# A four-layer graph network on one core: the first dummies, the first transposes and the first weight transfer rearranged

## The chip, the core and the metric

The kernel runs on one core of a Trainium2 chip. The metric is the device time of one execution in microseconds (us), the median of several runs. The program is written by hand: each engine has its own list of instructions, and semaphores order them. `ev("name")` makes or finds a semaphore.

## The reference, cut to what matters

```python
edge_index = jnp.stack([src, dst])          # 1536 edges over 96 nodes
h = jnp.maximum(_layernorm(x, axis=-1), 0.0)  # x is 96 x 1024, float32
x = x + _L0_gnn_ref(h, ...)   # q, k, v = h @ w.T + b, then a second 1024 x 1024 projection of each,
                              # masked attention of 16 heads over the graph, and the projection wo
h = jnp.maximum(_layernorm(x, axis=-1), 0.0)
x = x + _L1_gnn_ref(h, ...)   # a sparse 1024 x 1024 product built from the edges
h = jnp.maximum(_layernorm(x, axis=-1), 0.0)
x = x + _L2_gnn_ref(h, ...)   # W (1024 x 1024), then a normalized sum over the graph
h = jnp.maximum(_layernorm(x, axis=-1), 0.0)
x = x + _L3_gnn_ref(h, ...)   # W1 (1024 x 256), relu, W2 (256 x 1024), each with the graph sum
return x
```

## The kernel before, in words

The weights are eight 1024 x 1024 matrices and two smaller ones, 34 chunks of 1 MB. A chunk holds two k tiles (TPC = 2) of 128 rows by 1024 columns. SyncE loads x first and then the chunks, in the order of use, into the seven slots of `raw`; from the eighth chunk on it first waits until the slot's old chunk has been used (`whole_used`, `lo_done`). Each slot has a semaphore in `raw_in`, which `wait_raw` waits for.

The six matrices q, k, iq, ik, v, iv are multiplied by `weights_stay`: for each k tile and each of eight output tiles, two halves of 64 columns of the weights are loaded into TensorE, and 96 columns of the transposed activations stream through. Each such float32 product shows in the trace as two weight loads and two matmuls, so one chunk is 64 matmul records. The last layers' matrices are split into two parts by ScalarE (L350) and VectorE (L458) first.

The start of the kernel is what the change touches:

- TensorE waits for five constants of GpSimd (`consts`), of which the fourth is the identity `ident`, and then runs WARM_UP = 12 dummy products of `ident` with itself (`keep_busy`, L744), whose output is never read.
- VectorE sets constants, waits for x, takes the row statistics in two halves (`bn`, L482) and joins them (`aggregate`, L486). Then it casts the column numbers `iota_i` to float (`iota`, L505) and writes the centred and clipped first half of x into `u` (L514). ScalarE takes the root (L364), VectorE its reciprocal (L490), and `a_s` is the identity scaled by it (L513). The second half of `u` follows.
- TensorE multiplies columns of `u` by `a_s`, which transposes and scales at once: eight k tiles of 96 columns of h, four each in PSUM banks 2 and 3 (`pair_of_halves`, L749; output `ps`, event `tr_h`).
- VectorE copies bank 2 to `h_t[:, 0:4]` (L522). ScalarE waits for that copy and copies bank 3 to `h_t[:, 4:8]` (L377).
- TensorE waits for the first copy and multiplies the first chunk of q. Three bfloat16 products of `coef` and `erow` follow, which put cell numbers into banks 5 to 7 for VectorE, then the second chunk of q, and, after the second copy, the rest. The outputs of q are in banks 0 and 1.

All matmuls are recorded by one helper and have the line L675, so they are told apart by their tiles.

Of the kernel before, what the change touches and what calls it, by code (L numbers as in the profile page):

```python
# [19 lines left out]
N = 96  # L20
# [19 lines left out]
CPL = KT // TPC  # L40
# [9 lines left out]
LOADS = WHOLE + PARTED  # L50
# [1 line left out]
SPLIT_RING = 5  # L52


WARM_UP = 12
KEEP_BUSY = (3, 6, 4)
ROWS = N + 1

# [1 line left out]
def gnn_kernel(nc, x, weights, bias_t, bias_rows, b1_row, edge_cols, edge_w, edge_rows, type_w, out):  # L60
    f32, f32r, bf16, i32 = (mybir.dt.float32, mybir.dt.float32r, mybir.dt.bfloat16, mybir.dt.int32)
    ALU = mybir.AluOpType
    ACT = mybir.ActivationFunctionType
# [3 lines left out]
    with ctx:  # L67
        def sb(name, shape, dt=f32):
            return ctx.enter_context(nc.sbuf_tensor(name, shape, dt))
# [5 lines left out]
        raw = sb("raw", [P, RAW_RING, CW])  # L75
# [7 lines left out]
        h_t = sb("h_t", [P, KT, N])  # L83
# [7 lines left out]
        u = sb("u", [N, D])  # L91
# [39 lines left out]
        iota_i = sb("iota_i", [P, N], i32)  # L131
        iota = sb("iota", [P, N])
        ident = sb("ident", [P, P])
        ones = sb("ones", [P, N])
# [27 lines left out]
        ps = ctx.enter_context(nc.psum_tensor("ps", [P, 8, HALF], f32))  # L162
# [18 lines left out]
        def part_of(kt):  # L181
            return next(i for i, (_, a, b) in enumerate(PARTS) if a <= kt * P < b)

        def part_ps(i):
            bank, a, b = PARTS[i]
            return ps[0:N, bank, 0:b - a]


        raw_in = [sem(f"raw_in{i}") for i in range(RAW_RING)]
# [4 lines left out]
        consts = sem("consts")  # L194
        S = {}

        def ev(name):

            if name not in S:
                S[name] = sem(name)  # L200
            return S[name]
# [4 lines left out]
        def raw_slot(c):  # L206
            return LOADS.index(c) % RAW_RING

        def wait_raw(eng, c):
            eng.wait_ge(raw_in[raw_slot(c)], 16 * (LOADS.index(c) // RAW_RING + 1))  # L210
# [11 lines left out]
        def stored(c):  # L222

            name, i = c
            return NCHUNK - 2 + ["W1", "W2"].index(name) if name in ("W1", "W2") else STORED.index(name) * CPL + i

        def columns(tile):

            return slice(0, CW) if tile is None else slice(tile * D, (tile + 1) * D)
# [6 lines left out]
        @block.sync  # L236
        def _(sp_):
            sp_.dma_start(xa[0:N, :], x).then_inc(ev("x_in"), 16)
            for n, c in enumerate(LOADS):
                if n >= RAW_RING:  # L240
                    old = LOADS[n - RAW_RING]
                    if old in WHOLE:
                        sp_.wait_ge(whole_used, WHOLE.index(old) + 1)
                    else:
                        sp_.wait_ge(lo_done, TPC * (split_index(old) + 1))
                sp_.dma_start(raw[:, raw_slot(c), :], weights[stored(c)]).then_inc(raw_in[raw_slot(c)], 16)
                if c == ("iq", 1):
                    sp_.wait_ge(ev("x_parts"), 1)
                    for r in (0, 32):
                        sp_.dma_start(b_rows[r:r + 4, :], bias_rows).then_inc(ev("b_in"), 16)  # L250
                    sp_.dma_start(b_rows[DH:DH + 1, :], bias_rows[2:3, :]).then_inc(ev("b_in"), 16)
            sp_.wait_ge(ev("result"), 2)
            sp_.dma_start(out[:, MID:D], xa[0:N, MID:D]).then_inc(ev("stored0"), 16)
            sp_.wait_ge(ev("stored0"), 16)
# [76 lines left out]
        def _(act):  # L331
# [34 lines left out]
            def centred_part(i, key):  # L366
# [5 lines left out]
            root(0)  # L372
            act.wait_ge(ev("row_in"), 16)
            act.activation(erow, erow_i, ACT.Copy).then_inc(ev("erow"), 1)
            act.wait_ge(ev("tr_h"), 2)
            act.wait_ge(ev("h_t"), 1)
            act.activation(h_t[:, 4:8, :], ps[:, 3, 0:4 * N].rearrange("p (k n) -> p k n", k=4),  # L377
                           ACT.Copy).then_inc(ev("h_t"), 1)

            act.wait_ge(ev("neg_abs"), 1)  # L380
            act.activation(spb[:], spa[:], ACT.Exp).then_inc(ev("sp_exp"), 1)
# [12 lines left out]
            for b in range(4):  # L394
                act.wait_ge(ev("row_max"), b + 1)
                for k in range(4):
                    h = 4 * b + k
                    last = act.activation(probs[:, h, :], probs[:, h, :], ACT.Exp, bias=nmx[:, h:h + 1], scale=-1.0,  # L398
                                          accum_out=sm[:, h:h + 1])
# [33 lines left out]
            for k in range(2):  # L433
                s = slice(k * P, (k + 1) * P)
# [8 lines left out]
        def _(dve):  # L443
# [3 lines left out]
            def link(ins):  # L447

                chain[0] += 1
                ins.then_inc(done, 1)  # L450
                dve.wait_ge(done, chain[0])
# [45 lines left out]
            dve.memset(thirds[:, DH:DH + 1], 1.0).then_inc(ev("thirds"), 1)  # L497
            link(dve.memset(coef[:], 1.0))
            dve.memset(coef[0:1, :], float(N)).then_inc(ev("coef"), 1)
            dve.wait_ge(ev("x_in"), 16)  # L500
            link(bn(0, 0, xa[0:N, 0:HALF]))
            link(bn(0, 1, xa[0:N, HALF:D]))
            aggregate(0, 2)
            dve.wait_ge(consts, 1)
            link(dve.tensor_copy(iota[:], iota_i[:]))  # L505

            dve.wait_ge(ev("mv0"), 1)
            for hf in range(2):
                s = slice(hf * HALF, (hf + 1) * HALF)
# [8 lines left out]
                                  ALU.is_equal).then_inc(ev("onehots"), 1)  # L518


            dve.wait_ge(ev("tr_h"), 1)
            dve.tensor_copy(h_t[:, 0:4, :], ps[:, 2, 0:4 * N].rearrange("p (k n) -> p k n", k=4)).then_inc(ev("h_t"), 1)  # L522
            dve.wait_ge(ev("ecol_in"), 16)
            dve.tensor_copy(ecol[:], ecol_i[:]).then_inc(ev("ecol_f"), 1)
            dve.wait_ge(ev("ecol_f"), 1)
# [12 lines left out]
            for c in range(EC):  # L538
                s = slice(P * c, P * c + P)
# [133 lines left out]
        def _(pe):  # L673
            def mm(o, l, r, start, stop, shared=False):
                return pe.matmul(o, l, r, start=start, stop=stop, skip_group_check=shared)  # L675
# [13 lines left out]
            def weights_stay(name, ci, z):  # L689

                c = (name, ci)
                wait_raw(pe, c)
                w = raw[:, raw_slot(c), :].rearrange("p (t n) -> p t n", t=TPC)

                def columns_of(ot, t):

                    kt = TPC * ci + t
                    for half in range(2):
                        r = slice(DH * half, DH * half + DH)
                        o = ot * P + DH * half  # L700
                        last = mm(ps[r, 2 * y_slot[name] + ot // 4, ot % 4 * N:ot % 4 * N + N], w[:, t, o:o + DH],
                                  z[:, kt, :], kt == 0 and ot % 4 == 0, kt == KT - 1, shared=True)
                    return last

                if ci < CPL - 1:
                    for t in range(TPC):
                        for ot in range(KT):
                            last = columns_of(ot, t)
                else:
                    for ot in range(KT):  # L710
                        for t in range(TPC):
                            last = columns_of(ot, t)
                        if ot == KT // 2 - 1:
                            last.then_inc(ev(f"{name}_low"), 1)
                last.then_inc(whole_used, 1)
# [28 lines left out]
            def keep_busy(n):  # L744

                for _ in range(n):
                    mm(ps[:, 6, 0:P], ident[:], ident[:], True, True)

            def pair_of_halves(bank, k, rows, kt):  # L749

                for half in range(2):
                    r = slice(DH * half, DH * half + DH)
                    c0 = kt * P + DH * half
                    last = mm(ps[r, bank, k * N:(k + 1) * N], rows[:, c0:c0 + DH], a_s[:], True, True)
                return last

            pe.wait_ge(consts, 5)
            keep_busy(WARM_UP)

            pe.wait_ge(ev("scale0"), 1)  # L760
            for b in range(2):
                pe.wait_ge(ev("h0"), b + 1)
                for k in range(4):
                    kt = 4 * b + k
                    last = pair_of_halves(2 + b, k, u, kt)
                last.then_inc(ev("tr_h"), 1)


            pe.wait_ge(ev("h_t"), 1)
            weights_stay("q", 0, h_t)  # L770

            pe.wait_ge(ev("coef"), 1)
            pe.wait_ge(ev("erow"), 1)
            for b in range(3):
                last = mm(ps[:, 5 + b, :], coef[:], erow[:, b * HALF:(b + 1) * HALF], True, True)
            last.then_inc(ev("cells"), 1)
            weights_stay("q", 1, h_t)
            pe.wait_ge(ev("h_t"), 2)
            for ci in range(2, CPL):
                weights_stay("q", ci, h_t)  # L780
            for ci in range(CPL):
                weights_stay("k", ci, h_t)
# [3 lines left out]
            for c in range(EC):  # L786
                last = mm(ps[0:N, 5, 0:2 * N], src_oh[:, c, 0, :], dst_oh[:, c, :, :].rearrange("p a n -> p (a n)"),
                          c == 0, c == EC - 1)
            last.then_inc(ev("graph_mm"), 1)
            for c in range(EC):  # L790
                for i in range(3):
                    last = mm(ps[0:N, 6, 0:N], dst_oh[:, c, 0, :], src_oh[:, c, 1 + i, :],
                              c == 0 and i == 0, c == EC - 1 and i == 2)
# [25 lines left out]
            for pair in range(2):  # L819
                for k in range(4):  # L820
                    for odd in range(2):
                        kt = 4 * pair + k
                        r = slice(DH * odd, DH * odd + DH)
                        last = mm(ps[0:N, 4 + 2 * pair + odd, k * N:(k + 1) * N], q2t[r, kt, :], k2t[r, kt, :], True, True)
# [100 lines left out]
            for kt in range(KT):  # L925
# [4 lines left out]
                s = slice(kt * MID, (kt + 1) * MID)  # L930
# [3 lines left out]
                last = mm(ps[0:N, 3, 0:MID], lo_z[:, kt, :], hi, False, kt == KT - 1)  # L934
# [8 lines left out]
            for n, (_, a, b) in enumerate(PARTS):  # L943
# [4 lines left out]
                for t in range(TPC):  # L948
                    pe.wait_ge(ev("ag_l"), t + 1)
                    last = mm(part_ps(n), zl[:, t, :], hi[:, t, a:b], False, t == TPC - 1, shared=True)  # L950
# [36 lines left out]
```

## Time and profile before

| | |
|---|---|
| time, median of 3 runs | 131.03 us (130.9 to 131.19) |
| the profiled execution's own time | 131.44 us |
| its span, first to last instruction | 129.7 us |
| TensorE busy with matmuls | 121.1 us, 93% |
| TensorE busy with weight loads | 111.4 us, 86% |
| VectorE, ScalarE, GpSimd busy | 72.0, 47.1, 24.7 us |
| moved by DMA | 36.83 MB, mean 284 GB/s |

PE is TensorE's matmul side and PEld its weight loads; DVE is VectorE, ACT ScalarE, POOL GpSimd and SP SyncE; a q behind a name is that engine's queue of instructions that only issue. Times of the trace are counted from the span's start. A matmul's record reaches beyond the start of the next, since matmuls are pipelined. Idle time in square brackets is that just before a group, with what ended it. "Issue" stands for idle time that ended on nothing that the profile shows.

### The profile page before, as it was taken

What the parts mean: (1) busy time and instruction counts of PE and PEld (TensorE: products, weight loads), DVE (VectorE), ACT (ScalarE), POOL (GpSimd) and SP (SyncE); (2) the same over time, 40 slices, a digit from 0 to 9 for tenths busy, and PEclk for the clock granted to TensorE, in tenths of its full rate; (3) what the DMA queues carried; (4) which work ended last, traced back from release to release, by engine and by line L of the source; (5) the groups of instructions that cost most, each with busy time, mean ns of one, the idle gap of its engine ahead of it and who ended that gap; (6) DMA issues with size and microseconds to landing.
All of it is one profiled execution on the core that took longest, in us unless ns stands there. A gap on an engine that the chain in (4) does not pass through costs nothing.

```text
span 129.7 us, 4501 instructions
## 1 busy us (share of the span) xinstructions
PE 121.1 (93%) x2037; PEld 111.4 (86%) x2037; DVE 72.0 (55%) x146; ACT 47.1 (36%) x89; POOL 24.7 (19%) x55
## 2 busy tenths in 40 slices
PE   3989999979999999999899999999998899999990
PEld 3987998979998999999799999988786788788970
DVE  2678999702231060131942658669946699447741
ACT  4176700000007000000592569567931499007110
POOL 5038899600077000000054000000000000000000
PEclk9999999999999999999999999999999999999999
DMA  4999999999999999999939999799940000000004
GB/s 116 404 411 412 414 422 417 414 412 395 417 419 419 414 417 407 409 409 404 379 109 392 402 404 361 248 387 417 427 169 0 0 5 0 0 0 0 5 0 121
DMA packets 5853, 36.83 MB, mean 284 GB/s; under 512 B 1181, under 2 KB 1278, under 8 KB 1482
## 3 DMA queue, kind: packets, MB, share of 16 engines
q1 hardware_dynamic: 5138, 36.38, 69.8%
q8 instruction: 16, 0.26, 0.8%
q10 hardware_dynamic: 696, 0.17, 0.6%
q14 instruction: 3, 0.02, 0.0%
HBM read 36.15 MB, written 0.39 MB: 282 GB/s over the span
## 4 chain that ended last, share of the span: by engine, by line
PE 86%; DVE 6%; DMA 3%; issue 2%; ACT 0%; DVEq 0%
PE ps L675 84%; DMA xa<-x 3%; DVE stats L482 2%; PE ps L834 1%; DVE u L648 1%; DVE mv L486 1%; PE ps L862 1%; DVE a_s L652 0%; DVE rstd L490 0%; DVE xa L669 0%; DVE u L633 0%; PE ps L808 0%; DVE u L514 0%; DVE a_s L513 0%; DVE a_s L636 0%
## 5 line engine op out<-in xcount | busy, mean ns | idle before, releaser
L675 PE MATMUL ps<-h_t,raw 128*64 128x96 f32 x768 | 33.4, 247 | 1.5 <-issue 1.5
L675 PEld LDWEIGHTS ps<-h_t,raw 128*64 128x64 f32 x768 | 32.1, 137 | 2.8 <-issue 2.5
L458 DVE TENSOR_TENSOR w_lo<-raw,w_hi 128x2048 fp32r<-128x2048 f32 x10 | 22.6, 2287 | 3.3 <-ACT w_hi L350 3.3
L350 ACT ACTIVATE w_hi<-raw 128x2048 fp32r<-128x2048 f32 x10 | 18.9, 1909 | 6.1 <-DMA raw<-weights 5.2
L398 ACT ACTIVATE arena<-arena,nmx 96x96 f32<-96x96 f32 x16 | 5.7, 360 | 21.5 <-DVE nmx L603 21.5
L675 PE MATMUL ps<-q_t,raw 128*64 128x96 f32 x256 | 11.3, 247 | 0.3 <-issue 0.3
L675 PEld LDWEIGHTS ps<-q_t,raw 128*64 128x64 f32 x256 | 10.8, 137 | 0.6 <-issue 0.4
L675 PE MATMUL ps<-z_t,raw 128*64 128x96 f32 x256 | 11.1, 246 | 0.0
L675 PE MATMUL ps<-k_t,raw 128*64 128x96 f32 x256 | 11.0, 246 | 0.0
L675 PEld LDWEIGHTS ps<-z_t,raw 128*64 128x64 f32 x256 | 10.8, 137 | 0.1
L675 PEld LDWEIGHTS ps<-k_t,raw 128*64 128x64 f32 x256 | 10.7, 137 | 0.1
L675 PE MATMUL ps<-ident 128*128 128x128 f32 x50 | 7.9, 320 | 2.1 <-POOL digit L268 2.1
L675 PEld LDWEIGHTS ps<-ident 128*128 128x128 f32 x50 | 7.3, 231 | 2.5 <-POOL digit L268 2.1
L675 PE MATMUL ps<-w_hi,set_b_hi 128*96 128x256 f32 (+1 forms) x32 | 8.7, 314 | 0.0
L388 ACT ACTIVATE dsq<-deg 96x2 f32<-96x2 f32 x1 | 0.2, 204 | 23.4 <-DVE deg L574 23.4
L675 PE MATMUL ps<-w_hi,set_b_lo 128*96 128x256 f32 (+1 forms) x32 | 8.6, 308 | 0.0
L675 PE MATMUL ps<-w_lo,set_b_hi 128*96 128x256 f32 (+1 forms) x32 | 8.6, 308 | 0.0
L675 PE MATMUL ps<-w_hi,set_a_hi 128*96 128x256 f32 (+1 forms) x30 | 8.2, 321 | 0.2 <-ACT set_a_hi L357 0.2
L469 DVE TENSOR_TENSOR arena<-ps,bt 128x384 f32<-128x384 f32 x4 | 2.2, 558 | 11.0 <-PE ps L675 11.0
L482 DVE BATCH_NORM_STATS2 stats<-ps 96x6 f32<-96x256 f32 (+1 forms) x9 | 4.5, 514 | 6.6 <-PE ps L675 6.6
L675 PE MATMUL ps<-w_lo,set_a_hi 128*96 128x256 f32 (+1 forms) x30 | 8.1, 318 | 0.0
L325 POOL TENSOR_TENSOR arena<-arena,rs 96x384 f32<-96x384 f32 x4 | 3.2, 825 | 24.9 <-DVE rs L608 24.9
(146 smaller groups left out, 168.1 us busy)
## 6 DMA issues: line engine op xcount, KB each, us to landing
raw<-weights SPq DMA_DIRECT2D x34, 1024.0 KB, 7.9
xa<-x SPq DMA_DIRECT2D x1, 384.0 KB, 3.4
out<-xa SPq DMA_DIRECT2D x1, 288.0 KB, 2.6
out<-xa ACTq DMA_DIRECT2D x1, 96.0 KB, 2.1
xa<-bias_rows SPq DMA_DIRECT2D x2, 16.0 KB
bt<-bias_t ACTq DMA_DIRECT2D x1, 24.0 KB, 12.4
ecol_i<-edge_cols ACTq DMA_DIRECT2D x1, 18.0 KB, 3.4
arena<-edge_rows ACTq DMA_DIRECT2D x1, 12.0 KB
```

The lines of the kernel that those rows point to most:

```text
L325: pool.tensor_tensor(probs[:, 4 * b:4 * b + 4, :], probs[:, 4 * b:4 * b + 4, :], rs[:, 4 * b:4 * b + 4].unsqueeze(2).broadcast_to((N, 4, N ...
L350: act.activation(w_hi[:, i % SPLIT_RING, s], raw[:, raw_slot(c), s], ACT.Copy)\
L388: act.activation(dsq[:], deg[:], ACT.Sqrt).then_inc(ev("dsq"), 1)
L398: last = act.activation(probs[:, h, :], probs[:, h, :], ACT.Exp, bias=nmx[:, h:h + 1], scale=-1.0, accum_out=sm[:, h:h + 1])
L458: dve.tensor_tensor(w_lo[:, i % SPLIT_RING, s], raw[:, raw_slot(c), s], w_hi[:, i % SPLIT_RING, s].bitcast(f32), ALU.subtract)\
L469: dve.tensor_tensor(dst[:, 4 * b:4 * b + 4, :], yt_ps(y_slot[name], b), bt[:, bias_of[name], 4 * b:4 * b + 4].unsqueeze(2).broadcast_to((P ...
L482: return dve.bn_stats(stats[:, i, seg, :], xt)
L486: dve.bn_aggr(mv[:, i, :], stats[:, i, 0:nseg, :]).then_inc(ev(f"mv{i}"), 1)
L648: dve.tensor_scalar(u[:, SL[part]], part_ps(part), mv[:, i, 0:1], 0.0, ALU.subtract, ALU.max)\
L675: return pe.matmul(o, l, r, start=start, stop=stop, skip_group_check=shared)
L834: last = pe.transpose(ps[0:N, 4 + b, k * N:(k + 1) * N], probs[:, 4 * b + k, :], ident[0:N, 0:N])
L862: last = pe.transpose(v2_ps(b)[:, k * P:(k + 1) * P], q_t[:, 2 * b + k, :], ident[:])
```

## The change

The dummies multiply `ones` (96 columns, set by VectorE) instead of `ident`, wait only for `ones`, and are 17 instead of 12. The transposes of h go to four banks, 2 to 5, two k tiles each, with an event after each; VectorE copies banks 2 and 3 and ScalarE banks 4 and 5, under two separate events. TensorE starts q's first chunk after the first of VectorE's two copies; the cell products wait for both of ScalarE's copies too. The first chunk of weights is loaded by two DMAs, one for each k tile, with a semaphore of its own for the first. VectorE's cast to `iota` stands ahead of its wait for x.

```diff
-WARM_UP = 12
+WARM_UP = 17
+        def h_ps(b):
+            return ps[:, 2 + b, 0:2 * N].rearrange("p (k n) -> p k n", k=2)
...
-                sp_.dma_start(raw[:, raw_slot(c), :], weights[stored(c)]).then_inc(raw_in[raw_slot(c)], 16)
+                if n == 0:
+                    s = columns(0)
+                    sp_.dma_start(raw[:, 0, s], weights[stored(c)][:, s]).then_inc(ev("first_tile"), 16)
+                    s = columns(1)
+                    sp_.dma_start(raw[:, 0, s], weights[stored(c)][:, s]).then_inc(raw_in[0], 16)
+                else:
+                    sp_.dma_start(raw[:, raw_slot(c), :], weights[stored(c)]).then_inc(raw_in[raw_slot(c)], 16)
...
-            act.wait_ge(ev("tr_h"), 2)
-            act.wait_ge(ev("h_t"), 1)
-            act.activation(h_t[:, 4:8, :], ps[:, 3, 0:4 * N].rearrange("p (k n) -> p k n", k=4),
-                           ACT.Copy).then_inc(ev("h_t"), 1)
+            for b in (2, 3):
+                act.wait_ge(ev("tr_h"), b + 1)
+                act.activation(h_t[:, 2 * b:2 * b + 2, :], h_ps(b), ACT.Copy).then_inc(ev("h_tb"), 1)
...
+            dve.wait_ge(consts, 1)
+            link(dve.tensor_copy(iota[:], iota_i[:]))
             dve.wait_ge(ev("x_in"), 16)
             link(bn(0, 0, xa[0:N, 0:HALF]))
             link(bn(0, 1, xa[0:N, HALF:D]))
             aggregate(0, 2)
-            dve.wait_ge(consts, 1)
-            link(dve.tensor_copy(iota[:], iota_i[:]))
...
-            dve.wait_ge(ev("tr_h"), 1)
-            dve.tensor_copy(h_t[:, 0:4, :], ps[:, 2, 0:4 * N].rearrange("p (k n) -> p k n", k=4)).then_inc(ev("h_t"), 1)
+            for b in range(2):
+                dve.wait_ge(ev("tr_h"), b + 1)
+                dve.tensor_copy(h_t[:, 2 * b:2 * b + 2, :], h_ps(b)).then_inc(ev("h_ta"), 1)
...
-                wait_raw(pe, c)
+                if c == LOADS[0]:
+                    pe.wait_ge(ev("first_tile"), 16)
+                else:
+                    wait_raw(pe, c)
...
                     for t in range(TPC):
+                        if t == 1 and c == LOADS[0]:
+                            wait_raw(pe, c)
...
-            pe.wait_ge(consts, 5)
-            keep_busy(WARM_UP)
+            pe.wait_ge(ev("ones"), 1)
+            for _ in range(WARM_UP):
+                mm(ps[0:N, 6, 0:N], ones[:], ones[:], True, True)
...
-            for b in range(2):
-                pe.wait_ge(ev("h0"), b + 1)
-                for k in range(4):
-                    kt = 4 * b + k
-                    last = pair_of_halves(2 + b, k, u, kt)
+            for b in range(4):
+                pe.wait_ge(ev("h0"), b // 2 + 1)
+                for k in range(2):
+                    last = pair_of_halves(2 + b, k, u, 2 * b + k)
                 last.then_inc(ev("tr_h"), 1)
...
-            pe.wait_ge(ev("h_t"), 1)
+            pe.wait_ge(ev("h_ta"), 1)
             weights_stay("q", 0, h_t)
+            pe.wait_ge(ev("h_tb"), 2)
...
-            weights_stay("q", 1, h_t)
-            pe.wait_ge(ev("h_t"), 2)
-            for ci in range(2, CPL):
+            pe.wait_ge(ev("h_ta"), 2)
+            for ci in range(1, CPL):
                 weights_stay("q", ci, h_t)
```

## Rows read from the trace of the kernel before

**Rows 1.** The page, part 4: the chain that ended last
```profile
PE 86%; DVE 6%; DMA 3%; issue 2%; ACT 0%; DVEq 0%
```

**Rows 2.** The chain in order of time to 12 us (start us, us, what)
```profile
0.78 3.41 DMA xa<-x
4.19 0.02 issue
4.21 0.70 DVE stats L482
...
5.66 0.20 DVE mv L486
5.87 0.08 DVE iota L505
5.95 0.03 issue
5.98 0.28 DVE u L514
...
6.57 0.28 DVE a_s L513
6.84 0.04 issue
6.89 1.54 PE ps L675 x32
```

**Rows 3.** Timeline, VectorE, start to 11 us (start us, us, instruction)
```profile
0.90 0.14 DVE L494 MEMSET ones<- 128x96 f32 x1
1.57 0.17 DVE L499 MEMSET coef<- 1x128 bf16 x1
6.38 0.15 DVE L490 RECIPROCAL rstd<-std 96x1 f32<-96x1 f32 x1
7.82 0.56 DVE L522 COPY h_t<-ps 128x384 f32<-128x384 f32 x1 [0.59 <-PE ps L675]
```

**Rows 4.** Timeline, PE and PEld, start to 12 us
```profile
2.12 4.39 PE L675 MATMUL ps<-ident 128*128 128x128 f32 x24 [2.12 <-POOL digit L268]
6.89 1.35 PEld L675 LDWEIGHTS ps<-a_s,u 96*64 96x64 f32 x32 [0.57 <-DVE a_s L513]
8.43 2.67 PEld L675 LDWEIGHTS ps<-h_t,raw 128*64 128x64 f32 x64 [0.19 <-DVE h_t L522]
11.22 0.82 PE L675 MATMUL ps<-z_t,coef 2*128 2x512 bf16 x3
```

**Rows 5.** Tile ident, PE alone, 2.2 to 5.0 us and 5.3 to 6.6 us (min/median/max ns)
```profile
L675 PE MATMUL ps<-ident x13: 421/421/579, 2.1 to 4.8; 128*128 128x128 f32 x13
L675 PE MATMUL ps<-ident x11: 274/275/344, 5.1 to 6.2; 128*128 128x128 f32 x11
```

**Rows 6.** Windows of PE: us, busy (matmuls), granted clock, DMA share, GB/s
```profile
2.40:5.00 2.60, 2.60 (x13) 1.00 0.99 358
...
126.75:129.70 2.95, 0.00 (x0) 1.00 0.44 133
```

**Rows 7.** DMA issues in a window that holds chunk 0's, then chunk 3's (last: us to landing)
```profile
raw<-weights SPq DMA_DIRECT2D x1, 1024.0 KB, 5.7
raw<-weights SPq DMA_DIRECT2D x1, 1024.0 KB, 13.3
```

**Rows 8.** Timeline, SyncE's queue, windows with chunk issues
```profile
1.21 0.42 SPq L246 DMA_DIRECT2D raw<-weights  x1
2.62 1.17 SPq L246 DMA_DIRECT2D raw<-weights  x2
14.87 0.33 SPq L246 DMA_DIRECT2D raw<-weights  x1
17.51 0.33 SPq L246 DMA_DIRECT2D raw<-weights  x1
```

**Rows 9.** Lines by form, the last 30 us; lines, whole span: copies of 192 columns
```profile
L478 DVE TENSOR_TENSOR set_a_lo<-ps,set_a_hi 128x192 fp32r<-128x192 f32 x4 | 1.3, 358 | 0.6 <-ACT set_a_hi L357 0.6
L357 ACT ACTIVATE set_b_hi<-ps 128x192 fp32r<-128x192 f32 x8 | 2.6, 331 | 0.7 <-PE ps L675 0.7
```

**Rows 10.** DMA in 2.7 to 3.0 us (x, rows of 4 KB), then in 35 to 60 us (chunks, rows of 8 KB)
```profile
DMA packets 25, 0.10 MB, mean 341 GB/s; under 512 B 0, under 2 KB 0, under 8 KB 25
q1 hardware_dynamic: 25, 0.10, 94.1%
...
DMA packets 1411, 10.30 MB, mean 412 GB/s; under 512 B 158, under 2 KB 158, under 8 KB 158
q1 hardware_dynamic: 1406, 10.22, 99.4%
```

**Rows 11.** Timeline, PE: the idle times put down to issue
```profile
21.82 5.50 PE L675 MATMUL ps<-h_t,raw 128*64 128x96 f32 x128 [0.23 <-issue]
28.01 4.12 PE L675 MATMUL ps<-h_t,raw 128*64 128x96 f32 x94 [0.69 <-issue]
...
40.61 6.25 PE L675 MATMUL ps<-q_t,raw 128*64 128x96 f32 x144 [0.32 <-issue]
...
63.59 0.63 PE L675 MATMUL ps<-h_t,raw 128*64 128x96 f32 x10 [0.60 <-issue]
```

**Rows 12.** The page, part 3: the queue that brings instructions (packets, MB, share)
```profile
q8 instruction: 16, 0.26, 0.8%
```

## The prediction, on record before the change was run

> **What bounds the kernel.** I read the chain that ended last first: 86% of it is TensorE, and VectorE, DMA and issue share what is left [rows 1]. The change touches the first 12 us only, so I read the same chain in order of time there [rows 2]. It shows that until 6.89 us TensorE bounds nothing: the chain is x's transfer (landed at 4.19), the row statistics, `u`, the reciprocal and `a_s`. From 6.89 on it is TensorE for good. A saving counts, then, if it brings TensorE's real work forward, and nothing else in this change can.
>
> The timelines of VectorE and TensorE give the joints. Dummies run from 2.12 and are over by about 6.5; the transposes wait for `a_s` (0.57 us idle of weight loads before them), and q's first chunk waits 0.19 us for the copy `h_t` [rows 4]. That 0.19 is all that the copies cost today: the copy ends at 7.82 + 0.56 = 8.38 [rows 3], while the last transposes are being issued until 6.89 + 1.35 = 8.24.
>
> **The dummies.** Now they wait for `ones`, done at 0.90 + 0.14 = 1.04 [rows 3], and start at about 1.1 in place of 2.12. Before, a matmul of 128 columns had a record of 421 ns up to about 5 us and of 275 ns afterwards [rows 5]: TensorE went from 1.2 to 2.4 GHz at some 5.1 us, 3.0 us after its first matmul, though the granted clock of the windows is printed as 1.00 for that time too [rows 6]. What one dummy record costs in throughput: at the low level the first 13 began between 2.12 and 4.84, so (4.84 - 2.12) / 13 = 0.21 us each. A product of 96 by 96 has three quarters of the loaded and streamed columns: an estimate of 0.16 us, and half of it, 0.08, at the high level. 17 products are 34 records. If the clock rises at 5.1 again, 25 of them are done by then, the other 9 take 0.7 us, and the end is 5.8; if it rises 3.0 us after the new start, at 4.1, the end is 4.1 + 15 x 0.08 = 5.3; if it doesn't rise, 1.1 + 34 x 0.16 = 6.5. All three are before the transposes can start, at 6.8 (next part), so the dummies cost nothing and, in the profiled execution, save nothing: the transposes ran at the high level before too (32 records in 1.54 us [rows 2], 0.048 each). Bounds: 0 to the rivals below.
>
> **The cast of `iota`.** It moves from 5.87 to VectorE's idle time between 1.74 and 4.21 [rows 2, 3] (its input is GpSimd's first product, long done), so it is free there. At the old place the chain shows 0.08 us of it, and `u` started at 5.98, 0.12 after the statistics were joined. With the two other joints at 0.02 to 0.04 us, I take 0.08 as saved. ScalarE's root runs beside the first half of `u` and does not come last: the reciprocal started 0.40 after `u` [rows 2, 3]. So `a_s` and the transposes start at 6.89 - 0.08 = 6.81. Bounds 0 and 0.11.
>
> **Four banks, two engines.** A copy of 192 columns has no row for this operation; the nearest are 358 ns on VectorE and 331 ns on ScalarE from PSUM, both of 128 x 192 [rows 9]; the bounds are these and the 0.56 us of today's double width. The transposes of a bank take 8 x 0.042 = 0.34 us (1.35 / 32 per record [rows 4]); the first bank's are complete at 6.81 + 0.34 + 0.2 (the tail of a record, about 0.25 long against 0.04 of pace) = 7.35, and VectorE's first copy ends at 7.35 + 0.36 = 7.71. Even at 0.56 it ends at 7.91. The transposes are issued until 6.81 + 1.35 = 8.16. So q's first chunk waits for no copy: it starts at 8.16 in place of 8.43. This removes the 0.19 us; the sum with `iota` is 0.27. Nothing is late next: VectorE's second copy ends at about 8.07, before k tiles 2 and 3 are wanted, at 8.16 + 2.64 at the earliest; ScalarE's end at about 8.4 and 8.75, while the cell products, which now wait for them since they write bank 5, come at 8.16 + 2.64 = 10.8. Queued behind ScalarE's copies is a table load, and behind VectorE's the casts of the edges; both start 0.2 to 0.3 us sooner.
>
> **The first chunk as two DMAs.** Chunk 0 landed at 1.21 + 5.7 = 6.91 [rows 7, 8], 1.5 us before 8.43 and still 1.25 before 8.16, so splitting it removes no wait: gain 0. Its cost is one more issue, 0.42 us of SyncE's queue [rows 8], with chunk 1 issued at 2.1 where its data is not moved before about 6.9. Rows of 4 KB could move less well than rows of 8 KB. For x, 25 packets took 94.1% of 16 engines over 0.3 us, 0.18 us each; a whole chunk's packets, 1253 of them without the small ones, took 99.4% of 16 x 25 us, 0.32 each [rows 10]. Two halves are 0.36 against 0.32: eight rows per engine, 0.3 us later at most. The tightest chunk after it is chunk 3, landed at 2.62 + 13.3 = 15.9 [rows 7, 8] and used from 17.5, when the chunk before it had been used and its slot was refilled [rows 8]; 17.25 after the change. 1.3 us of cover over a cost of 0 to 0.3: nothing on the path. The Trainium skill (DMA: Bandwidth & Descriptors, Measured) has 1 MB as the size from which a transfer is efficient and some 2 us fixed for each DMA; by this rule two halves would be about 2 us worse than one whole. The rows speak against it so far: 10.30 MB of queued chunks moved in 25 us, 412 GB/s [rows 10].
>
> **The rest of the path.** Does a start 0.27 us earlier arrive at the end? Chunks take 2.64 us (14.87 to 17.51 [rows 8]). TensorE's idle times after 12 us are not waits for weights: they fall in the middle of chunks, and 21.82 and 28.01 have 128 matmuls between them, as 28.01 to 40.61 holds two times 128 [rows 11]. 128 matmuls and their loads are 256 instructions, and 16 blocks of 16 KB come over the instruction queue [rows 12]. I read these four idle times, 1.84 us in all, as waits for instructions, whose transfers lie under the weights' traffic. The Trainium skill (Runtime: NRT & Kernel Launch, Instruction fetch mechanics) also has blocks of 256 instructions and calls their cost mostly hidden; by its rule these gaps would be nothing, by the rows they are 1.84 us. The change adds 5 x 4 = 20 instructions ahead of them, so each block border falls 10 matmuls, some 0.4 us of work, sooner. If a block is asked for when TensorE enters the one before, the chain of blocks moves with TensorE and the gain survives, as does the number of gaps. I take 0 for the shift, with bounds of -0.3 (the smallest of the gaps vanishes) and +0.3 (one more appears).
>
> **Sum.** 0.08 + 0.19 = 0.27 us off the profiled execution's 131.44, its span 129.7 going to 129.4. That execution is 0.4 above the median of the runs; taken off the median, 131.03 - 0.27 = 130.76, 0.21% less. A change within 0.2% (0.26 us) is about what a measurement of this kernel can't tell from none, so the forecast lies on that edge.
>
> **Rivals.**
> - Likeliest, 0.50: the gain of 0.27 arrives whole, give or take 0.15: 130.6 to 130.9.
> - Nothing arrives, 0.22: a later wait swallows it. For it: four gaps of up to 0.69 us that depend on transfers, not on TensorE [rows 11]. Against it: they are spaced by instructions. 131.03, from 130.9 to 131.15.
> - More arrives, 0.13: the rise of the clock came later in the ordinary runs than in the profiled one. Had it come after 6.9, the 24 old dummies would end at 2.12 + 24 x 0.21 = 7.2, 0.3 us too late, and the transposes at the low level would take up to 1.35 us more; the new ones end by 6.5 in any case and start the rise 1 us sooner. That is worth 0.3 to 1 us more, 130.0 to 130.5. Against it, the three runs spread by 0.29 us only. The Trainium skill (TensorE: Matmul & The Clock Gate, What's actually happening) has the moment of the rise vary from run to run, as the monitor runs freely.
> - Slower, by the clock, 0.06: the dummies now end at 5.3 to 5.8 and TensorE idles 1.0 to 1.5 us before the transposes, in place of 0.4. If the clock falls there, or doesn't rise at all, and needs another 3.0 us of work as at the start, half of that is lost: 1.5 - 0.27, 132.3. It decides from the moment that the level is low at 6.81. Against it: at the end the granted clock stays 1.00 through 2.95 us without a matmul [rows 6].
> - Slower, by the split, 0.03: each transfer has a fixed cost that the stream doesn't hide. x's 384 KB took 3.41 us from issue to landing [rows 2], and at 412 GB/s [rows 10] only 0.95 of it is data; if the second half adds the other 2.4 us to every chunk behind it, chunk 3 lands at 18.3, 1.05 after it is wanted: 131.03 - 0.27 + 1.05 = 131.8. It decides from a delay of 1.3 us. This is the mechanism of the page on DMA of the Trainium skill named above.
> - Slower, by the block borders, 0.06: one or two more gaps like the 0.69: 131.3 to 131.5.
>
> The range of 8 in 10 reaches from the middle of the third case to the borders' case: 130.2 to 131.35; the likeliest alone, 130.6 to 130.9. Faster by over 0.2%: somewhat over half of the likeliest, and the third: 0.44. Slower: the last three less a part of the borders' case, and an edge of the second: 0.13. Within 0.2%: 0.43.
>
> **What would show it.** In the profile after: first dummy at 1.1; dummies over by 5.3 to 6.5; `u` at 5.9; transposes at 6.8 with records of about 0.25 us; two VectorE copies near 0.36; no idle time put down to `h_t` before q, which starts at 8.16; chunk 3 landed by 16.2; four gaps put down to issue, some 0.4 us sooner than 21.6, 27.3, 40.3 and 63.0 less the gain. The prediction is wrong if x lands at another time by more than 0.1 us (all hangs on it), if the transposes start at the low clock, or if q starts sooner and the end doesn't.

## The result: slower, by 0.8%

The kernel before took 130.88 us (22 runs) and the changed one 131.97 us (22 runs); the ratio is 1.0084, with a 95% interval from 1.0065 to 1.0102. The profiled execution's span went from 129.7 to 130.3 us. The forecast was 130.76, with a range up to 131.35. Here and below, medians are over all runs and ratios leave out the disturbed ones, so a ratio can differ from that of the medians.

The front of the kernel went mostly as foreseen, but for two terms. This is the chain in order of time of the changed kernel (start us, us, what), which answers to [rows 2]:

```profile
0.79 3.79 DMA xa<-x
4.57 0.03 issue
4.60 0.02 DVEq L510
4.62 0.05 issue
4.67 0.70 DVE stats L490
...
6.12 0.22 DVE mv L494
6.33 0.02 issue
6.36 0.36 DVE u L522
...
6.95 0.28 DVE a_s L521
```

and this its timeline of TensorE, VectorE and ScalarE up to q, which answers to [rows 3, 4]:

```profile
1.10 5.45 PE L684 MATMUL ps<-ones 128*96 128x96 f32 x34 [1.10 <-DVE ones L502]
7.27 1.54 PE L684 MATMUL ps<-a_s,u 96*64 96x96 f32 x32 [0.72 <-DVE a_s L521]
7.87 0.69 DVE L531 COPY h_t<-ps 128x192 f32<-128x192 f32 x2 [0.26 <-PE ps L684]
8.53 0.66 ACT L386 ACTIVATE h_t<-ps 128x192 f32<-128x192 f32 x2 [0.50 <-PE ps L684]
8.64 2.81 PE L684 MATMUL ps<-h_t,raw 128*64 128x96 f32 x64
```

The dummies start at 1.10 and are over by 6.55. The four copies take 0.69 and 0.66 us for two each, and no idle time before q is put down to `h_t` any more: from the transposes' start to q's it is 1.37 us where it was 1.54. But x lands 0.38 us later in this execution (4.57 for 4.19), and with it everything up to `a_s`. q starts at 8.64, 0.21 later than before.

From there on the work is the same, and its first matmul of the o layer is a marker: it started at 83.44 before, 75.01 us after q, and starts here 75.42 after q.

```profile
84.06 0.60 PE L684 MATMUL ps<-x_hi,pick_x 97*96 97x512 f32 x2
```

The 0.41 us between are, to within the rounding, idle times put down to issue: the four of [rows 11] sum to 1.84 us, the four of this execution to 2.21. Again multiples of 128 matmuls lie between them. Two of the old places, 21.82 and 63.59, have next to no idle time any more, and two new ones, at 46.07 and 52.23, have more:

```profile
27.05 4.51 PE L684 MATMUL ps<-h_t,raw 128*64 128x96 f32 x104 [0.42 <-issue]
39.87 5.50 PE L684 MATMUL ps<-q_t,raw 128*64 128x96 f32 x128 [0.44 <-issue]
46.07 1.23 PE L684 MATMUL ps<-q_t,raw 128*64 128x96 f32 x25 [0.69 <-issue]
52.23 1.37 PE L684 MATMUL ps<-k_t,raw 128*64 128x96 f32 x26 [0.66 <-issue]
```

The transfers are where the kernels differ before that. The windows from 3 to 6 us (us, busy matmuls, granted clock, DMA share, GB/s), first of the kernel before:

```profile
3.00:4.00 1.00, 1.00 (x7) 1.00 1.04 332
4.00:5.00 1.00, 1.00 (x6) 1.00 0.96 383
5.00:6.00 1.00, 1.00 (x10) 1.00 1.09 451
```

and of the changed one:

```profile
3.00:4.00 1.00, 1.00 (x9) 1.00 0.98 243
4.00:5.00 1.00, 1.00 (x8) 1.00 0.80 210
5.00:6.00 1.00, 1.00 (x8) 1.00 0.88 303
```

Its issues of the two halves and of chunk 1 (last: us to landing), which answer to [rows 7]:

```profile
raw<-weights SPq DMA_DIRECT2D x1, 512.0 KB, 5.9
raw<-weights SPq DMA_DIRECT2D x1, 512.0 KB, 6.7
raw<-weights SPq DMA_DIRECT2D x1, 1024.0 KB, 8.8
```

The halves, issued at 1.21 and 1.68, landed at 7.1 and 8.4, where the whole chunk had landed at 6.9. Chunk 1, issued at 2.15, landed at 10.95 in place of 9.5. So the stream of weights runs 1.4 us late there, and 1.0 at chunk 6 (24.35 for 23.38), though TensorE waits for no chunk.

### The profile page after: what moved, and what is told of

Same layout as the page of the kernel before. It is cut to its first block, busy times and chain, and to the rows that moved or that the text cites. A ratio compares the mean times of both kernels' runs of the same rounds, so it can differ in the third digit from the quotient of the medians.

```text
span 130.3 us, 4523 instructions
## 1 busy us (share of the span) xinstructions
PE 122.0 (94%) x2047; PEld 112.5 (86%) x2047; DVE 72.2 (55%) x147; ACT 47.3 (36%) x90; POOL 24.9 (19%) x55
## 4 chain that ended last, share of the span: by engine, by line
PE 86%; DVE 6%; DMA 3%; issue 3%; ACT 0%; DVEq 0%
PE ps L684 84%; DMA xa<-x 3%; DVE stats L490 2%; PE ps L848 1%; DVE u L657 1%; DVE mv L494 1%; PE ps L876 1%; DVE a_s L661 0%; DVE rstd L498 0%; DVE xa L678 0%; DVE u L522 0%; DVE u L642 0%; PE ps L822 0%; DVE a_s L645 0%; DVE a_s L521 0%
## 5 line engine op out<-in xcount | busy, mean ns | idle before, releaser
L684 PE MATMUL ps<-h_t,raw 128*64 128x96 f32 x768 | 32.8, 246 | 0.4 <-issue 0.4
L684 PE MATMUL ps<-w_hi,set_a_lo 128*96 128x256 f32 (+1 forms) x30 | 7.7, 317 | 0.0
L373 ACT ACTIVATE std<-mv,eps_t 96x1 f32<-96x1 f32 x4 | 1.2, 295 | 16.0 <-DVE mv L494 16.0
```

Of the source, the lines that this page charges most:

```text
L373: act.activation(std[:, i:i + 1], mv[:, i, 1:2], ACT.Sqrt, bias=eps_t[0:N, :]).then_inc(ev(f"std{i}"), 1)
```

## The experiments

Ratios are to the kernel before on the same chip. "The whole-chunk kernel" is the changed one with its first chunk loaded by one DMA.

**The parts.** Edits: no_split takes the split out of the changed kernel; split_alone and dummies_alone put one part into the kernel before.

```diff
-                if n == 0:
-                    s = columns(0)
-                    sp_.dma_start(raw[:, 0, s], weights[stored(c)][:, s]).then_inc(ev("first_tile"), 16)
...
-                else:
-                    sp_.dma_start(raw[:, raw_slot(c), :], weights[stored(c)]).then_inc(raw_in[raw_slot(c)], 16)
+                sp_.dma_start(raw[:, raw_slot(c), :], weights[stored(c)]).then_inc(raw_in[raw_slot(c)], 16)
```

> The changed kernel, its first chunk of weights loaded whole by one DMA again; all else as changed. Theory S (the split of the first chunk is the whole loss: its rows of 4 KB hold up x by 0.4 us and the stream of weights by 1.4 us, which later lengthens the waits for instructions): x lands near 4.2 us, chunk 0 near 6.95, q starts near 8.17, and the time is 0.2 to 0.3 us below the kernel before, 0.998 of it. Theory D (the longer row of dummies and its 20 further instructions are the loss): still 1.006 to 1.009, with x landing near 4.6.

> The kernel before with the split of the first chunk alone. Theory S: x lands near 4.6 us, chunk 0 near 8.4, q starts 0.4 us later than before (8.8), and with 0.4 more of waits for instructions the ratio is 1.006 to 1.009. Theory D: 1.000, x near 4.2.

> The kernel before with the new dummies alone (17 products of ones, waiting for ones only). Theory S: 0.999 to 1.001, all instants as before but for the waits for instructions, whose borders fall 10 matmuls sooner. Theory D: 1.005 or more.

Measured on one chip: no_split 131.09 us, 0.9976 (0.9940 to 1.0011); split_alone 131.67, 1.0028 (0.9994 to 1.0062); dummies_alone 130.99, 0.9993 (0.9956 to 1.0030). The dummies and their 20 instructions show no loss: theory D falls. The split costs: split_alone is 0.58 us above no_split and 0.68 above dummies_alone. Against the kernel before alone this would not be settled, since its interval reaches below 1, and the expected 1.006 was missed. Chunk 1 landed 8.7 us after its issue at 2.15 with the split, and 7.9 and 7.7 after 1.68 without. But x landed at 4.28 in split_alone and at 4.40 in no_split, so the part of theory S that has the split hold up x is not borne out.

The ratios near 1 hide something. The kernel before has two groups of times: of its 58 executions beside these runs and those of the next paragraph, 32 lie from 130.4 to 131.45 us, about 130.8, and 26 above, about 132.0. With the new dummies and a whole first chunk (no_split, dummies_alone, no_split_again) only 4 of 36 are above 131.45, and the others lie about 131.0; with the old dummies in banks_alone and iota_alone it is 9 of 22. So the new dummies do change something, and it is no gain in the common execution but fewer of the long ones. What makes these long is not shown.

**The pair again, and the banks alone.** changed_again and no_split_again alter nothing; banks_alone is the kernel before with

```diff
+            for b in (2, 3):
+                act.wait_ge(ev("tr_h"), b + 1)
+                act.activation(h_t[:, 2 * b:2 * b + 2, :], h_ps(b), ACT.Copy).then_inc(ev("h_tb"), 1)
```

and its counterparts on VectorE and TensorE.

> The changed kernel once more, nothing altered, on the same chip as the three others of this call. Theory S and L together: ratio 1.005 to 1.010 and 0.8 to 1.1 us above the kernel with the first chunk loaded whole. x's landing in this execution tells whether the split holds up x: near 4.55 again if it does, anywhere from 4.1 to 4.6 if that was chance. The transposes start 2.70 us after x lands in either case, as in the kernels before and after.

> The changed kernel with the first chunk loaded whole, once more. Ratio 0.996 to 1.000; x lands anywhere from 4.1 to 4.6; chunk 0 lands by 7.1, where the split kernel's lands at 8.3 or later.

> The kernel before with the four banks and the two engines' copies alone: 17 hundredths of a us saved between the transposes and q (1.37 in place of 1.54), nothing else: ratio 0.998 to 1.000.

Measured on one chip: changed_again 131.82, 1.0037 (1.0003 to 1.0070), under the expected 1.005; no_split_again 131.00, 0.9989 (0.9956 to 1.0022); banks_alone 131.18, 0.9955 (0.9912 to 0.9998), with half of its times in either group, so its ratio says little. The split is worth 0.82 us here; all but one time of no_split_again are at or below 131.24, all of changed_again above 131.35. x landed at 4.29 with it and at 4.14 without. Over all traces x lands from 4.05 to 4.54 without the first chunk's split (thirteen of them) and from 4.28 to 4.58 with it in any form (five): the 0.38 us of the profiled pair were mostly chance. The marker separates the two better. q and marker of changed_again:

```profile
8.36 2.81 PE L684 MATMUL ps<-h_t,raw 128*64 128x96 f32 x64
...
84.00 0.59 PE L684 MATMUL ps<-x_hi,pick_x 97*96 97x512 f32 x2
```

and of no_split_again:

```profile
8.20 2.81 PE L678 MATMUL ps<-h_t,raw 128*64 128x96 f32 x64
...
83.08 0.60 PE L678 MATMUL ps<-x_hi,pick_x 97*96 97x512 f32 x2
```

That is 75.64 against 74.88 us. The changed kernel and split_alone have 75.42 and 75.11; no_split 74.42, dummies_alone 74.30, iota_alone 73.88, the kernel before 75.01 and banks_alone 75.13. So single executions of the two kinds just touch. The work between is the same; what differs is the sum of the waits that stand 128 matmuls (256 instructions) apart, called waits at block borders from here on.

banks_alone's trace shows another thing: its 24 old dummies all ran at the low clock, the transposes started late, and q at 9.11 only.

```profile
L678 PE MATMUL ps<-ident x24: 421/421/579, 2.1 to 7.2; 128*128 128x128 f32 x24
```

`a_s` was ready at 6.81 + 0.27 = 7.08 there, and the transposes started at 7.54: the third rival's mechanism, in one execution of a kernel with the old dummies. It took 132.24 us, in the upper of the two groups, though q was only some 0.6 us late by it. In the three other traces with the old dummies the records get short after 4.97 to 5.48 us, and no trace with the new dummies has late transposes. That would fit the rarer long executions; one trace does not show it.

**Lateness without a split.** lag_stream sends 0.59 MB into `k_t` and `q_t` behind chunk 1, lag_clean 0.39 MB into a slot that is free. This is lag_clean's:

```diff
+                if n == 1:
+                    sp_.dma_start(raw[:, 6, 0:768], weights[0][:, 0:768]).then_inc(ev("extra"), 16)
```

> The changed kernel with the first chunk loaded whole, and behind chunk 1 two further transfers, 3 KB and 1.5 KB for each of 128 partitions, 0.59 MB in all, into k_t and q_t before they are used. They make the stream of weights 1.4 us late without touching x or chunk 0. Theory L (a late stream keeps the queues full for longer, and so the waits for instructions long): q starts as with one DMA (near 8.4 us), no chunk is waited for, but the idle times put down to issue sum to 0.6 to 1.0 us more than with one DMA; ratio to the kernel before 1.002 to 1.006. Theory X (the loss is x landing late and the start of q alone): 0.998.

> The changed kernel with the first chunk whole and one further transfer behind chunk 1, 3 KB for each partition, 0.39 MB, into the slot that chunk 6 fills later; SyncE waits for it before it issues chunk 6. The stream is some 1.0 us late from chunk 2 on, as in the changed kernel, and nothing before it is touched. Theory L: no wait for weights, the idle times at the borders of 256 instructions sum to 3.2 to 3.6 us between 20 and 65 us (whole first chunk: 2.3 to 3.0), ratio 1.003 to 1.006. Rival (the split harms by something else): sum 2.3 to 3.0 and ratio 0.998 to 0.999.

lag_stream: 132.63, 1.0139 (1.0065 to 1.0213), but TensorE waited 0.7 us for a chunk, since the small rows made the stream later than meant. lag_clean: 132.37, 1.0096 (1.0065 to 1.0127), above the 1.003 to 1.006 expected. It too had a wait for a chunk, 0.4 us, which wasn't expected, and its waits at borders. From q (8.16) to the marker (84.05) it took 75.89 us, and without the chunk's wait, 0.58 from start to start, 75.3, as the split kernels. A summary of TensorE's waits in it (us, times, longest):

```profile
PE ps L682 <- issue: 2.2, 4, 0.9
PE ps L682 <- DMA raw<-weights: 0.4, 1, 0.4
```

The same summary gives 2.3 us of issue for lag_stream, 2.2, 2.1 and 2.5 for the three traces with the first chunk split as in the change, and 1.8, 1.8, 1.7, 1.1, 1.1 and 0.9 for the kernel before, no_split_again, banks_alone, no_split, dummies_alone and iota_alone. So a late stream goes with longer border waits, without a split too.

The border near 52 us tells the kinds apart best. These are changed_again and no_split_again:

```profile
52.25 1.37 PE L684 MATMUL ps<-k_t,raw 128*64 128x96 f32 x26 [0.66 <-issue]
47.20 5.46 PE L678 MATMUL ps<-k_t,raw 128*64 128x96 f32 x127
```

All five traces with a stream some 1 us late or more (the three splits, lag_stream and lag_clean) have 0.66 to 0.93 us of idle time there; of the six others iota_alone has 0.24 and the rest none. Both kernels above crossed the border before it at the same time, 46.09 and 46.07. The next block of 16 KB on the instruction queue [rows 12] began to move at 49.66 in changed_again and at 48.66 in no_split_again, and took 1.1 us in both. So the late stream lengthens the time until the block's transfer begins, not the transfer.

**Less queued.** In the whole-chunk kernel SyncE is held to a lead of five chunks up to chunk 21 (short_lead), up to 28 (short_lead_all), or of six up to 21 (short_lead_6). This is short_lead_all's:

```diff
+                if 5 <= n < 29:
+                    sp_.wait_ge(whole_used, n - 5 + 1)
-                if n >= RAW_RING:
+                elif n >= RAW_RING:
```

> The changed kernel with the first chunk loaded whole, and with SyncE allowed only five chunks ahead of the last one used, for chunks 5 to 21, in place of seven. Theory L: with 4 chunks queued in place of 6 the instructions come some 0.8 us sooner, the idle times put down to issue between 20 and 65 us fall from 2.5 us to under 1.5 and the ratio is 0.985 to 0.992. If the time that an instruction block takes does not hang on how much is queued, the sum stays at 2.5 and the ratio 0.998. If TensorE waits for weights instead, 1.00 or more.

> The kernel of the shorter lead with the limit of five chunks kept up to chunk 28, so that no burst of transfers follows it. Theory L: the two idle times at 66.7 and 72.5 us of that kernel, 1.7 us, which stand at borders of 256 instructions while the burst was moved, go away, and the ratio falls from 1.005 to 0.990 to 0.995. If they stand for something else they stay, and the ratio is 1.003 to 1.006.

> The changed kernel with the first chunk whole and a lead of six chunks up to chunk 21. Theory L: the queues run empty once, before 60 us, for up to 2.5 us, one or two of the border waits between 39 and 52 us vanish (0.6 to 0.9 us each) and the one chunk that is caught up later fits into the time in which the queues were idle anyway: ratio 0.990 to 0.996. If the waits come back later, as with five chunks, 0.998 to 1.002.

short_lead: 131.57, 1.0049 (1.0014 to 1.0084). short_lead_all: 135.36, 1.0292 (1.0237 to 1.0347). short_lead_6: 131.69, 0.9960 (0.9909 to 1.0011), with times from 129.8 to 133.8, so it is not settled: four of its twelve are below every one of the 140 of the kernel before on record (130.3 at least), and five, which the ratio leaves out, are at 132.0 or more. The first two miss their ratios clearly, but the mechanism shows in short_lead_all. From 34 to 70 us its windows read

```profile
34.00:40.00 6.00, 6.00 (x138) 1.00 0.74 255
40.00:50.00 10.00, 10.00 (x246) 1.00 0.99 385
50.00:60.00 10.00, 10.00 (x228) 1.00 0.97 376
60.00:70.00 10.00, 10.00 (x244) 1.00 0.83 321
```

and those of no_split_again

```profile
34.00:40.00 6.00, 5.57 (x121) 1.00 1.02 422
40.00:50.00 10.00, 9.30 (x223) 1.00 1.00 408
50.00:60.00 10.00, 10.00 (x238) 1.00 1.01 401
```

Less queued, every border wait after 34 us is gone (the last row shows that a border can also pass without one at 401 GB/s), and the marker stands at 81.51, 73.40 us after q and 1.5 less than in no_split_again. The price is paid behind it: the chunks of o come too late for their split, and TensorE waits for VectorE.

```profile
PE ps L867 <- DVE q_t L473: 3.9, 1, 3.9
```

In short_lead the waits between 34 and 60 us are gone too, and two come back in the burst that follows the limit, at 67.2 and 73.8 us. The stream has to run nearly without a pause to bring the last layers in time, so the waits are moved rather than removed.

**What in the split is slow.** split_rows cuts the first chunk by partitions, split_contiguous lays its halves out one behind the other, split_later cuts chunk 2 and split_second chunk 1 in place of chunk 0. The edits of split_rows and of split_contiguous:

```diff
-                    sp_.dma_start(raw[:, 0, s], weights[stored(c)][:, s]).then_inc(ev("first_tile"), 16)
+                    sp_.dma_start(raw[0:64, 0, :], weights[stored(c)][0:64, :]).then_inc(ev("first_tile"), 16)
...
-                    sp_.dma_start(raw[:, 0, s], weights[stored(c)][:, s]).then_inc(ev("first_tile"), 16)
+                    sp_.dma_start(raw[:, 0, s], first[0]).then_inc(ev("first_tile"), 16)
```

> The changed kernel, but the first chunk is cut by partitions: two DMAs of 64 rows of 8 KB each, and TensorE waits for both before q. If the 4 KB rows of the split are what is slow, this is as the kernel with one DMA (x near 4.2, chunk 0 near 7.0, ratio 0.998). If it is the number of DMAs or one more issue, it is as the changed kernel (x near 4.6, 1.008).

> The changed kernel, but the two halves of the first chunk lie in memory one behind the other, each with contiguous rows of 4 KB, in place of 4 KB out of rows of 8 KB. If the stride of the read is what slows the split, x lands near 4.2 us, chunk 0 near 7.0 and the ratio is 0.998. If it is the size of the rows in the destination or the number of DMAs, chunk 0 lands at 8.4 and the ratio is 1.008.

> The changed kernel with the first chunk loaded whole and chunk 2 loaded by two DMAs, one for each k tile, of 4 KB rows. If 4 KB rows out of a matrix with rows of 8 KB are slow whenever they are moved, the stream is 1.4 us late from chunk 2 on (landing at 13.8 in place of 12.4 us) and the ratio as in the run with the later stream; if it is slow at the start only, chunk 2 lands at 12.4 to 12.6 and the ratio is 0.998.

> The changed kernel with the first chunk whole and chunk 1 cut into its two k tiles. If a strided half is slow only as the first transfer of weights, chunk 0 lands near 7.1 us and chunk 1 near 9.9, 0.3 late, and chunk 6 near 23.6. If it is slow anywhere in the first 10 us, chunk 1 lands at 10.6 or later and chunk 6 at 24.3.

split_rows: 134.25, 1.0221 (1.0160 to 1.0281), worse than either case expected. 64 partitions at a time keep the DMA engines busy at half the rate, in the window from 3 to 6 us

```profile
3.00:6.00 3.00, 3.00 (x25) 1.00 1.04 221
```

and by its timeline TensorE idles 2.08 us for the chunk:

```profile
10.66 1.68 PE L682 MATMUL ps<-h_t,raw 128*64 128x96 f32 x32 [2.08 <-DMA raw<-weights]
```

So it says nothing on the size of rows. split_contiguous: 131.79, 1.0040 (0.9995 to 1.0085). Its windows show the rate between the two others:

```profile
3.00:4.00 1.00, 1.00 (x9) 1.00 1.13 330
4.00:5.00 1.00, 1.00 (x8) 1.00 0.92 332
5.00:6.00 1.00, 1.00 (x8) 1.00 0.92 357
```

The halves landed at 5.8 and 7.7 us and chunk 1 at 10.2, 0.7 late in place of 1.4. split_later: 131.65, 1.0037 (0.9999 to 1.0075), chunk 2 landing at 12.7 where no_split has 12.4. split_second: 131.42, 1.0024 (0.9991 to 1.0057), chunk 1 landing at 10.0 where no_split_again has 9.65. These are one execution each (split_later's took 133.34 us), and x's landing moves them by some tenths. Chunk 6 varies less: it landed at 23.28 to 23.38 us in six traces with all chunks whole, at 23.59 in split_later, 23.65 in split_contiguous, 23.84 in split_second and 24.35 to 24.45 in the three with the first chunk split in strided halves. So two strided halves cost 0.2 to 0.5 us behind other chunks and 1.0 to 1.1 as the first weights behind x, and when the reads are contiguous, half of the latter is gone by chunk 1 and more by chunk 6.

Rows of 4 KB are not slow as such. This is the changed kernel's weight queue from 4 to 5 us and from 6 to 7 us (packets, MB, share of 16 engines):

```profile
q1 hardware_dynamic: 52, 0.21, 79.4%
q1 hardware_dynamic: 103, 0.42, 101.4%
```

In the first, 52 packets of 4 KB, x's last and the first half's, took 0.24 us each and a fifth of the engines' time stayed empty; in the second, where most packets are rows of the same halves, twice as much was moved. The loss lies before some 6 us. Why it arises there is open. Neither split_contiguous nor split_second has idle time at the border near 52 us.

**The cast.**

```diff
+            dve.wait_ge(consts, 1)
+            link(dve.tensor_copy(iota[:], iota_i[:]))
             dve.wait_ge(ev("x_in"), 16)
```

> The kernel before with the cast to iota moved ahead and nothing else. By the prediction the transposes start 2.62 us after x lands, by the profile after 2.70, as before, since the wait for x now stands in VectorE's queue as an instruction of its own. Ratio 0.998 to 1.002 in both.

iota_alone: 131.07, 1.0004 (0.9957 to 1.0052). Its chain:

```profile
0.79 3.37 DMA xa<-x
4.16 0.03 issue
4.18 0.02 DVEq L502
4.21 0.05 issue
4.25 0.70 DVE stats L482
...
6.86 1.54 PE ps L675 x32
```

From x's landing (4.16) to the transposes it is 2.70 us; it is 2.70 in the kernels before and after too. The cast's 0.08 left the chain, and 0.07 came in before the statistics: the wait for x now follows the wait that the cast's link needs, and stands in VectorE's queue as an instruction of its own.

## Why the prediction was wrong, step by step

- **What bounds the kernel**: held. TensorE bounds it from the transposes on, x's transfer before.
- **The dummies**: held. Started at 1.10, over by 6.55, before the transposes, and the records got short at 6.0 only. Alone they give 0.9993, with fewer of the long executions, as told above; that they save nothing was read from one execution.
- **The cast**: the term 0.08 us measured 0.00. The chain showed what the cast took, and the price of the new place was left out.
- **Four banks**: held. 0.17 us where 0.19 was taken, and copies of 0.35 and 0.33 us each.
- **The first chunk as two DMAs**: this step failed. It took "a cost of 0 to 0.3" in the stream, and "1.3 us of cover", so "nothing on the path". The price came from x's packets of 4 KB, 0.18 us each with the engines busy for 94.1% of the time; in the changed kernel the engines moved 210 to 303 GB/s from 3 to 6 us against 332 to 451, and the stream was 1.4 us late at chunk 1. Chunk 3 landed at 16.73, where 16.2 at the latest was forecast. The cover was there, and no chunk came too late; but cover was looked for only at the chunks' users. The other traffic on the same DMA engines, TensorE's instructions, has no cover: the waits at borders grew by 0.4 us in the profiled pair, and by 0.8 us from q to the marker in changed_again against no_split_again.
- **The rest of the path**: half right. The idle times are waits for instructions, spaced by 128 matmuls, and the shift by 20 instructions shows no cost in dummies_alone. The number of gaps stayed four, but not their places: of the old ones, 28.01 and 40.61 came 0.96 and 0.74 us sooner, the first and the last went, and 46 and 52 us came. What was missed is that the time until a block comes hangs on the stream of weights. The stream brings a chunk in 2.55 us (1.05 MB at 412 GB/s [rows 10]) where TensorE uses one in 2.64; an estimate from these is that the 1.0 us by which chunk 6 is late at 24 us takes 11 chunks, some 29 us, to catch up, which reaches the borders at 46 and 52 us. The Trainium skill (Runtime: NRT & Kernel Launch, Instruction fetch mechanics) has the crossing of a block mostly hidden; with some 410 GB/s of other traffic the traces have up to 0.7 us of idle time at one in the kernel before and 0.9 in lag_clean, and with 376 none.
- **The rivals**: the split was given 0.03, by way of a chunk that comes too late, and the borders 0.06, by way of the instruction count. The truth joins the two: the split is the cause and the borders are where it is paid. 0.09 in all was too little for a part that could gain nothing. The third rival, the late rise of the clock, had 0.13; its mechanism stands in the trace of banks_alone, and the kernel before has its group of long times, but in the mean it is outweighed. The Trainium skill (DMA: Bandwidth & Descriptors, Anatomy of one DMA — SWDGE (gpsimd) path) has a fixed part of about 2 us for each DMA that GpSimd issues. These are issued by SyncE, and one DMA more cost 0.2 to 0.5 us in mid stream and 1.0 to 1.1 at the start.

What the runs leave open: the first comparison has the change at +1.1 us, the second at +0.5 (1.0037), and the split is worth 0.6 to 0.8. The two comparisons differ mostly in the kernel before, of which 6 of 22 executions were above 131.45 us in the first and 12 of 29 in the second. Without the split the kernel is at 0.9976 and 0.9989. The forecast of 0.998 for the other parts fits both, but not by its own sum, so that is luck: the cast gave nothing, the banks 0.17 us, and the common execution is no shorter than before (131.0 against 130.8); what lowers the mean is the smaller number of long executions.

## What to carry to other kernels

A transfer that is split where its landing wasn't waited for can only lose, and the loss need not be at its user: ask who else is served by the same DMA engines, the instructions of the busiest engine above all. When a stream is only 3 to 4% faster than its user, as here, lateness at the start stays for tens of microseconds. A wait that is moved can bring an instruction of its own along, as the 0.07 us of iota_alone. And a part that saves nothing in the profiled execution may still change how often the long executions come: look at all times, not at the ratio alone.

## What the runs showed of the hardware that was not expected

- TensorE's instructions come in blocks of 256 and are waited for at some borders in every kernel here: up to 0.7 us (0.94 from matmul to matmul) in the kernel before, up to 1.07 in the burst of short_lead. With the stream throttled to 255 to 385 GB/s these waits vanish.
- The clock rose from its lower to its upper level, 1.2 to 2.4 GHz, at very different moments after the first dummy, by the records that get short: in the kernel before after 3.0 us, in the changed one after 4.9, in banks_alone not before all 24 dummies had run, over 5 us. And it fell after a wait of 3.9 us: short_lead_all was granted half the clock, the lower level, from 84.5 to 90.5 us.

```profile
84.50:90.50 6.00, 4.47 (x32) 0.50 1.01 426
```

- DMAs to 64 partitions moved 221 GB/s from 3 to 6 us with all 16 engines busy (share 1.04); whole chunks to 128 moved 332 to 451 then. The strided halves were as slow, 210 to 303, but with engines partly idle (share 0.80 to 0.98).
